# Turning x and the attention output by transposing transfers instead of TensorE transposes

### What is the reference?

```python
def reference(x, ctx_1024, mask, g_xattn, g_ffn, Wq, Wk, Wv, Wo, w_gate, w_up, w_down):
    x = x + jnp.tanh(g_xattn[0]) * _L0_xattn_ref(_layernorm(x, axis=-1), ctx_1024, ctx_1024, mask, Wq, Wk, Wv, Wo)
    x = x + jnp.tanh(g_ffn[0]) * _L0_ffn_ref(_layernorm(x, axis=-1), w_gate, w_up, w_down)
    return x

# inside _L0_xattn_ref: softmax(q k^T / sqrt(32), masked) v for each head, then Wo
# inside _L0_ffn_ref:   _bitlinear(silu(_bitlinear(x, w_gate)) * _bitlinear(x, w_up), w_down)
def _act_quant(x):
    scale = 127.0 / jnp.clip(jnp.max(jnp.abs(x), axis=-1, keepdims=True), 1e-05)
    return jnp.clip(jnp.round(x * scale), -128.0, 127.0) / scale
```

### What does the change do?

The halves are split first, in token rows: ScalarE writes the high part from SBUF, VectorE the low part beside it, and one transposing transfer on SyncE's queue turns both into the tile that the matmuls read. There are four such transfers a group for x (128 x 1024 fp16) and eight for the attention output (128 x 512 fp16). The transposes on TensorE and the identity in fp32 are gone. The lists of all engines are written anew (the loop's for TensorE and SyncE are shown), and the four output and query banks are numbered through WB. Small tiles change places in SBUF to make room.

```diff
 TENSOR_ORDER = """
-    F:xq00 A:q00 F:xq10 A:q10 A:q20 A:q30 A:s00 F:gu00 A:s01 F:gu01 A:s10 A:s11 F:gu02 A:s20 A:s21 F:gu03 A:s30
+    F:xq00 F:xq10 A:q00 A:q10 A:q20 A:q30 A:s00 F:gu00 A:s01 A:s10 F:gu01 A:s11 F:gu02 A:s20 A:s21 F:gu03 A:s30
     A:s31 F:xq20 F:xq30 F:gu10 F:gu11 A:mT00 F:gu12 F:gu13 F:hT00 A:sc00 A:sc01 A:sc02 F:down00 A:sc03 A:sc04
-    F:gu20 F:gu21 A:sc10 A:sc11 A:pv00 F:gu22 A:pv01 F:gu23 A:pv02 F:hT10 A:sc12 A:pv03 A:sc13 A:sc14 A:aT00
-    F:down10 A:aT10 F:gu30 A:pv10 F:gu31 A:pv11 N:xT00 N:xT10 A:pv12 F:gu32 A:pv13 F:gu33 A:aT20 F:hT20 N:xT20
-    N:xT30 A:aT30 F:down20 A:wo00 A:wo10 F:hT30 A:wo20 F:down30 A:wo30
+    F:gu20 A:sc10 A:sc11 F:gu21 A:pv00 F:gu22 F:gu23 A:pv01 A:sc12 F:hT10 A:sc13 A:sc14 A:pv02 F:down10 A:pv03
+    F:gu30 A:pv10 F:gu31 A:pv11 F:gu32 A:pv12 F:gu33 A:pv13 A:wo00 F:hT20 A:wo10 F:down20 F:hT30 A:wo20 F:down30
+    A:wo30
 """
...
 SYNC_ORDER = """
-    A:qd00 A:qd10 A:qd20 A:qs00 A:qd30 A:kv00 A:m00 A:qs10 F:down00 F:down10 F:down20 A:kv10 A:x00 A:vl00 A:vl10
-    A:vl20 A:vl30 A:vl40 F:down30
+    A:qd00 A:qd10 A:qd20 A:qd30 A:qs00 A:qs10 A:m00 A:kv00 N:tx00 A:ta00 A:ta01 A:ta02 A:ta03 A:ta10 A:ta11
+    F:down00 F:down10 A:kv10 N:tx10 A:vl00 A:ta12 A:vl10 A:ta13 N:tx20 N:tx30 A:vl20 F:down20 A:x00 A:vl30
+    F:down30 A:vl40
 """
...
+            def x_transposed(g, t, _):
+                sp.wait_ge(xl_ready, g * TT + (t + 1))
+                if g:
+                    sp.wait_ge(q_mm, g * KC)
+                sp.dma_start_transpose(xT_parts[:, :, t * P:(t + 1) * P], xh[:, t % 2, :, :].rearrange("p u d -> p (u d)")).then_inc(xT_in[t], 16)
+
+            def a_transposed(g, hf, t):
+                at = TT * hf + t
+                sp.wait_ge(al_ready, g * (2 * TT) + (at + 1))
+                if g:
+                    sp.wait_ge(wo_mm, (g - 1) * TT + (t + 1))
+                sp.dma_start_transpose(aT_parts[:, 4 * hf:4 * hf + 4, t * P:(t + 1) * P],
+                                       ah[:, at % 2, :, :].rearrange("p u d -> p (u d)")).then_inc(aT_in[hf][t], 16)
...
-            def xT(g, t, _):
-                act.wait_ge(xT_mm, g * TT + (t + 1))
-                nc.scalar.activation(xT_hi[:, :, t * P:(t + 1) * P], pb[XBANK[t]][:, :].rearrange("p (c n) -> p c n", c=KC),
-                                     ACT.Copy).then_inc(xT_hi_ready, 1)
+            def x_high(g, t, _):
+                act.wait_ge(xn_ready, g * TT + (t + 1))
+                if t >= 2:
+                    act.wait_ge(xT_in[t - 2], g * 16 + 16)
+                elif not first(g):
+                    act.wait_ge(xT_in[t + 2], g * 16)
+                nc.scalar.activation(xh[:, t % 2, 0, :], xn[:, t % 2, :], ACT.Copy).then_inc(xh_ready, 1)
...
-            def a_high(g, cc, _):
-                act.wait_ge(aT_mm, g * KC + (cc + 1))
-                nc.scalar.activation(aT_hi[:, cc, :], pb[4][:, :], ACT.Copy).then_inc(aT_hi_ready, 1)
+            def a_high(g, hf, t):
+                at = TT * hf + t
+                act.wait_ge(norm_ready, g * (2 * TT) + (at + 1))
+                if at >= 2:
+                    act.wait_ge(aT_in[(at - 2) // TT][(at - 2) % TT], g * 16 + 16)
+                elif not first(g):
+                    act.wait_ge(aT_in[1][at + 2], g * 16)
+                nc.scalar.activation(ah[:, at % 2, 0, :], at32[:, t, :], ACT.Copy).then_inc(ah_ready, 1)
...
-            def a_low(g, cc, _):
-                dve.wait_ge(aT_hi_ready, g * KC + cc + 1)
-                V.tensor_tensor(aT_lo[:, cc, :], pb[4][:, :], aT_hi[:, cc, :], ALU.subtract).then_inc(aT_lo_ready, 1)
+            def a_low(g, hf, t):
+                at = TT * hf + t
+                dve.wait_ge(ah_ready, g * (2 * TT) + (at + 1))
+                V.tensor_tensor(ah[:, at % 2, 1, :], at32[:, t, :], ah[:, at % 2, 0, :], ALU.subtract).then_inc(al_ready, 1)
...
-            def xT(g, t, _):
...
-                for cc in range(KC):
-                    ins = T.transpose(pb[XBANK[t]][:, cc * P:(cc + 1) * P], xn[:, t % 2, cc * P:(cc + 1) * P], ident[:, :])
-                ins.then_inc(xT_mm, 1)
-
             def q(g, cc, _):
                 if cc == 0:
-                    pe.wait_ge(xT_lo_ready, g * TT + TT)
+                    for t in range(TT):
+                        pe.wait_ge(xT_in[t], g * 16 + 16)
...
-            def attn_transpose(g, cc, _):
...
-                for t in range(TT):
-                    ins = T.transpose(pb[4][:, t * P:(t + 1) * P], at32[:, t, (cc % 2) * P:(cc % 2 + 1) * P], ident[:, :])
-                ins.then_inc(aT_mm, 1)
-
             def wo(g, t, _):
+                for hf in range(2):
+                    pe.wait_ge(aT_in[hf][t], g * 16 + 16)
```

More of the change, by code:

```diff
@@ L72 @@
-    A:sc04 F:up20 F:gu20 F:up21 F:gu21 A:sc10 A:sc11 F:gu22 F:hq10 F:up22 F:gu23 F:hT10 A:sc12 A:aT00 A:sc13
-    A:sc14 F:up23 A:aT10 F:up30 F:gu30 F:up31 F:gu31 N:xT00 F:hq20 F:gu32 F:up32 N:xT10 F:gu33 A:aT20 F:hT20
-    N:xT20 F:up33 N:xT30 A:aT30 F:hq30 F:hT30 A:zq00 A:zq10 A:zq20 A:zq30
+    A:q00 A:q10 A:q20 F:xq00 F:xq10 A:q30 F:gu00 F:up00 F:gu01 F:up01 F:up02 F:gu02 F:gu03 F:up03 F:xq20 F:xq30
+    F:gu10 F:up10 F:gu11 F:up11 A:mT00 F:gu12 F:hq00 F:up12 F:gu13 F:hT00 F:up13 A:sc00 A:sc01 N:xh00 A:sc02
@@ L75 @@
+    A:sc03 A:sc04 F:gu20 A:sc10 F:up20 F:gu21 F:up21 F:hq10 F:gu22 F:up22 F:gu23 A:ah00 A:sc11 F:hT10 A:sc12
+    A:ah01 F:up23 A:sc13 A:sc14 A:ah02 F:gu30 N:xh10 A:ah03 F:gu31 F:up30 A:ah10 F:up31 F:hq20 F:up32 A:ah11
+    F:gu32 F:gu33 N:xh20 A:ah12 F:up33 F:hT20 F:hq30 N:xh30 A:ah13 F:hT30 A:zq00 A:zq10 A:zq20 A:zq30
 """
 VECTOR_ORDER = """
-    A:q00 A:q10 N:ln00 A:q20 A:q30 A:s00 F:gu00 A:s01 F:gu01 A:s10 A:s11 F:hm00 A:s20 A:s21 F:gu02 F:gu03 F:hm01
-    A:s30 A:s31 F:gu10 A:mh00 F:hm02 F:hm03 F:hs00 F:gu11 F:gu12 N:xn00 F:gu13 F:hm10 F:down00 F:hm11 F:hm12
@@ L79 @@
[L79 to L82, removed]
+    A:q00 A:q10 N:ln00 A:q20 A:q30 A:s00 F:gu00 A:s01 A:s10 A:s11 F:gu01 F:hm00 A:s20 A:s21 F:gu02 F:gu03 F:hm01
@@ new lines @@
+    A:s30 A:s31 F:gu10 A:mh00 F:hm02 F:hm03 F:hs00 F:gu11 N:xn00 F:gu12 N:xn10 F:hm10 F:gu13 F:hm11 F:down00
+    N:xl00 F:hm12 F:hm13 F:hs10 F:gu20 A:pv00 F:gu21 F:hm20 N:xn20 F:gu22 A:pv01 A:al00 F:gu23 F:hm21 A:al01
+    F:hm22 A:pv02 F:down10 A:al02 A:pv03 F:gu30 A:pv10 A:al03 F:hm23 F:hs20 A:al10 A:pv11 F:gu31 A:pv12 A:al11
+    F:gu32 A:al12 N:xl10 F:gu33 F:hm30 F:hm31 F:hm32 A:pv13 N:xn30 F:hm33 A:wo00 F:hs30 A:wo10 A:st00 F:down20
+    A:al13 A:st10 N:xl20 N:xl30 A:zn00 A:zn10 A:za00 A:wo20 A:za10 F:down30 A:st20 A:wo30 A:st30 A:zn20 A:za20
@@ L83 @@
+    A:zn30 A:za30
 """
 POOL_ORDER = """
-    F:gu00 N:l100 F:gu01 F:gu02 F:gu03 F:gu10 F:gu11 F:gu12 A:sc00 F:gu13 A:sc01 A:sc02 A:sc03 A:sc04 F:gu20
+    N:l100 F:gu00 F:gu01 F:gu02 F:gu03 F:gu10 F:gu11 F:gu12 A:sc00 A:sc01 F:gu13 A:sc02 A:sc03 A:sc04 F:gu20
     A:sc10 F:gu21 A:sc11 F:gu22 A:sc12 A:sc13 A:sc14 F:gu23 F:gu30 F:gu31 F:gu32 F:gu33 A:l200 A:l210 A:l300
@@ L96 @@
-    A:s31 A:mT00 A:sc00 A:sc01 A:sc02 A:sc03 A:sc04 A:sc10 A:sc11 A:sc12 A:pv00 A:pv01 A:sc13 A:pv02 A:sc14
-    N:xT00 A:pv03 A:aT00 N:xT10 A:aT10 A:pv10 N:xT20 A:pv11 A:pv12 N:xT30 A:pv13 A:aT20 A:aT30 A:wo00 A:wo10
-    A:wo20 A:wo30
+    W:km00 W:vm00 A:q00 A:q10 A:q20 A:q30 A:s00 A:s01 A:s10 A:s11 A:s20 A:s21 A:s30 A:s31 A:mT00 A:sc00 A:sc01
+    A:sc02 A:sc03 A:sc04 A:sc10 A:pv00 A:sc11 A:pv01 A:sc12 A:sc13 A:pv02 A:sc14 A:pv03 A:pv10 A:pv11 A:pv12
+    A:pv13 A:wo00 A:wo10 A:wo20 A:wo30
@@ L99 @@
 """
 SCALAR_FIRST = """
[L101 to L104, removed]
+    W:tn00 M:xh00 M:xh10 M:xh20 W:oh00 W:kh00 M:xh30 W:wh00 W:ws00 W:ws01 W:ws02 W:ws03 W:vh00 W:wt00 A:q00
@@ L105 @@
+    A:q10 A:q20 W:wt01 W:ws10 N:xh00 A:q30 W:wt02 W:wt03 W:wh10 W:ws11 W:ws12 N:xh10 A:mT00 W:ws13 A:sc00 A:sc01
+    W:wt10 A:sc02 W:wt11 N:xh20 W:wt12 A:sc03 A:sc04 A:sc10 W:wt13 A:sc11 A:ah00 A:sc12 A:ah01 N:xh30 A:sc13
+    A:sc14 W:ws20 A:ah02 A:ah03 W:ws21 W:ws22 W:ws23 A:ah10 A:ah11 A:ah12 A:ah13 W:wt20 W:wt21 W:wt22 W:wt23
+    A:zq00 A:zq10 A:zq20 A:zq30
 """
 VECTOR_FIRST = """
-    W:hd00 M:ln00 M:xn00 M:xn10 W:km00 W:wx00 W:kp00 M:xn20 W:wp00 M:xT00 M:xn30 W:kc00 M:xT10 W:vm00 W:wl00
@@ L108 @@
[L108 to L112, removed]
@@ L113 @@
-    A:zn00 A:zn10 A:st30 A:za00 A:zn20 A:za10 A:zn30 A:za20 A:za30
+    W:hd00 M:ln00 M:xn00 M:xn10 M:xl00 M:xn20 M:xl10 W:km00 M:xl20 W:wx00 W:kp00 W:wp00 M:xn30 W:kc00 W:es00
+    W:vm00 M:xl30 W:wl00 W:vp00 W:wm00 W:wu00 W:wc00 W:wu01 W:wc01 W:wu02 W:vc00 A:q00 N:ln00 W:wc02 W:wx10
+    A:q10 N:xn00 W:wu03 W:wc03 A:q20 A:q30 A:s00 W:wp10 A:s01 A:s10 A:s11 W:wl10 N:xn10 A:s20 A:s21 A:s30 A:s31
+    A:mh00 N:xl00 N:xn20 N:xl10 W:wm10 W:wu10 W:wc10 W:wu11 W:wc11 W:wu12 W:ys00 W:wc12 W:wu13 W:wc13 A:pv00
@@ L114 @@
+    N:xn30 A:pv01 A:al00 A:al01 A:pv02 A:pv03 A:pv10 N:xl20 A:pv11 A:al02 A:pv12 A:al03 A:pv13 N:xl30 W:wm20
+    A:al10 W:wu20 A:al11 W:wu21 W:wu22 W:wc20 A:al12 W:wc21 A:al13 W:wc22 W:wu23 A:wo00 W:wc23 A:st00 A:wo10
```

(85 more changed lines are left out.)

66 lines of the change are left out of this document (23 added, 43 removed).

### Where does the old version spend its time?

One profiled execution on the slowest core, in us unless ns is written; L12 is line 12 of the kernel. 1 busy time (PEld: TensorE's weight loads), 2 busy tenths in 40 slices (PEclk: granted clock), 3 DMA queues, 4 the chain that ended last, 5 costly groups with the idle time before them and its releaser, 6 DMA issues.

```text
span 1491.1 us, 29273 instructions
## 1 busy us (share of the span) xinstructions
PE 1392.6 (93%) x9088; PEld 742.1 (50%) x9408; DVE 1063.0 (71%) x2513; ACT 974.9 (65%) x1404; POOL 706.1 (47%) x1187
## 2 busy tenths in 40 slices
...
GB/s 297 195 163 57 92 16 95 40 85 51 49 102 14 119 14 91 49 56 79 20 131 14 87 46 82 51 41 101 20 123 15 92 49 56 77 21 64 37 15 29
DMA packets 86885, 105.86 MB, mean 71 GB/s; under 512 B 24366, under 2 KB 58030, under 8 KB 85320
## 3 DMA queue, kind: packets, MB, share of 16 engines
...
## 4 chain that ended last, share of the span: by engine, by line
PE 73%; DVE 11%; ACT 6%; issue 6%; POOL 1%; SPq 1%; DMA 1%; ACTq 0%; DVEq 0%; POOLq 0%
PE bank L1153 22%; PE bank L1175 15%; PE bank L994 7%; PE bank L995 7%; PE bank L996 7%; PE bank L1072 4%; PE bank L1091 2%; PE bank L1164 2%; ACT region L689 2%; PE bank L1103 2%; PE bank L1047 2%; PE bank L1094 1%; ACT up L677 1%; DVE region L942 1%; PE bank L1092 1%
## 5 line engine op out<-in xcount | busy, mean ns | idle before, releaser
L553 POOL TENSOR_TENSOR region<-region,up 128x512 f32<-128x512 f32 x256 | 331.6, 1298 | 353.3 <-DVE region L942 218.0
L1153 PE MATMUL bank<-tern_gate,region 128*128 128x512 fp8e4 x1024 | 264.2, 380 | 5.5 <-DVE region L942 4.7
L1153 PE MATMUL bank<-tern_up,region 128*128 128x512 fp8e4 x1024 | 263.7, 380 | 0.0
L1175 PE MATMUL bank<-tern_down,region 128*128 128x512 fp8e4 x1024 | 231.8, 379 | 11.4 <-ACT region L689 11.4
L544 POOL TENSOR_TENSOR work<-work 124x512 f16<-124x512 f32 x160 | 185.9, 1175 | 100.8 <-ACT work L644 93.3
L942 DVE SCALAR_TENSOR_TENSOR region<-region,bank 128x512 f32<-128x512 f32 x256 | 171.7, 680 | 59.6 <-ACT region L669 59.0
L677 ACT ACTIVATE up<-bank 128x512 f32<-128x512 f32 x256 | 155.1, 606 | 79.7 <-PE bank L1153 79.3
L669 ACT ACTIVATE region<-bank,fs 128x512 f32<-128x512 f32 x256 | 177.0, 692 | 32.2 <-PE bank L1153 30.9
L948 DVE TENSOR_REDUCE hmx<-region 128x1 f32<-128x512 f32 x256 | 167.7, 676 | 5.9 <-POOL region L553 5.9
L681 ACT ACTIVATE region<-region,fs 128x2048 f32<-128x2048 f32 x64 | 128.4, 2006 | 57.1 <-DVE fs L959 57.0
L653 ACT ACTIVATE region<-region,fs 128x512 f32<-128x512 f32 x64 | 46.2, 722 | 180.5 <-DVE fs L935 180.5
(11 more groups left out here) (147 smaller groups left out, 2557.5 us busy)
## 6 DMA issues: line engine op xcount, KB each, us to landing
q_stack<-q_rows SPq DMA_DIRECT2D x96, 256.0 KB, 4.6
...
q_rows<-q SPq DMA_DIRECT2D x64, 256.0 KB, 2.1
out_y<-o SPq DMA_DIRECT2D x64, 256.0 KB, 2.0
q_stack<-mT SPq DMA_DIRECT2D x32, 256.0 KB, 3.9
...
```

The source lines that it names most:

```text
L553: nc.gpsimd.tensor_tensor(ht, ht, up[:, n % 2, :], ALU.mult).then_inc(hmul_ready, 1)
L1153: ins = T.matmul(pb[2 * (n % 2) + w][:, :], xqT[:, k, tok], tern[w][:, k * FF + n * GT:k * FF + (n + 1) * GT], start=(k == 0), stop=(k == ...
L1175: ins = T.matmul(pb[2][:, :], hT[:, t % 2, k, :], tern[2][:, k * GT:(k + 1) * GT], start=(k == 0), stop=(k == FK - 1))
```

### How fast was the old version?

| what | before |
|---|---|
| median of 3 runs | 1491.89 us (1491.0 to 1491.93) |
| profiled execution | 1492.94 us, span 1491.1 us |
| TensorE busy, whole span | 1392.6 us (93%) |
| TensorE busy from 480 to 660 us | 177.73 of 180.00 us, granted clock 1.00 |
| VectorE, ScalarE, GpSimd busy | 71%, 65%, 47% |
| chain that ended last, TensorE's share | 73% |

### What was expected?

The prediction took TensorE to bound the kernel from the second token group on. It summed 1491.9 - 56 (transposes removed) + 9 (new waits) = 1445 us, range 1424 to 1488 us.

### Faster or slower?

Run time went down by 1.8%.

| what | before | after |
|---|---|---|
| median of 4 runs | 1491.91 us (1491.0 to 1493.83) | 1465.38 us (1464.43 to 1467.44) |
| span of the profiled execution | 1491.1 us | 1464.0 us |
| one stage of the loop | 85.25 us | 83.36 us |
| TensorE's waits in a stage (worked out, below) | 2.30 us | 3.95 us |
| VectorE's busy time in a stage | 62.2 us | 66.9 us |

The ratio is 0.9823, with a 95% interval from 0.9807 to 0.9838: 1.8% faster, 26.5 us. A stage is counted from one group's first score product to the next group's. In the profiled executions the fourteen stages of the loop are together 30.6 us shorter: 1.89 us for each of the steady ones, more for the first two and the last. What lies ahead of them is 0.7 us longer, what lies behind them 2.8 us, so the loop holds the whole gain.

What follows compares the result with a forecast made beforehand.

Steps and rivals of the forecast that it cites:

- TensorE bounds the stages, and 32 fp32 transposes of 0.11 us leave it: 3.5 us a stage.: TensorE, from the second token group on: it sets the pace, and removing a group's 32 fp32 transposes saves 3.5 us.
- Sixteen groups make 56 us, nearly all of it on the path.: TensorE over the whole run: removed transposes of sixteen groups total 56 us, nearly all of it shortening the run.
- The transposing transfers are quick enough.: SyncE's queue: attention-output transfers just fit about 6 us of TensorE work, judged by plain q-row loads landing in 4.6 us.
- The opposite case: SyncE's queue: twelve serial transfers of about 8 us need 96 us a group, time near 1640 us; slower overall had 0.20.
- ScalarE and VectorE keep about the same splitting work, and neither is full.: ScalarE and VectorE: splitting into high and low halves stays about the same, now from SBUF, with room on both engines.
- New waits give back 0.5 to 0.6 us a stage, 9 us in all.: Three new waits, for x and the attention output's two halves: 0.5 to 0.6 us a group lost, 9 us in all.

### Why the prediction came out as it did

The kernel became 1.8% faster, 1491.9 to 1465.4 us. The forecast was 1445 us, with a range from 1424 to 1488 us: the direction held, the gain was 26.5 us instead of 47. Of the 20 us that are missing, about 14 are larger waits and about 6 are the two ends of the run. That the range holds the time is owed to its width; what cost most, VectorE's low half, was put at nothing in the sum.

*TensorE bounds the stages, and 32 fp32 transposes of 0.11 us leave it: 3.5 us a stage.* Right, in size too. The stage's work on TensorE, without its waits, went from 82.95 to 79.41 us, 3.54 us less.

*Sixteen groups make 56 us, nearly all of it on the path.* Too large. The fourteen stages of the loop make 49.6 us. At the two ends nothing of the rest appeared: what lies ahead of the loop's stages became 0.7 us longer, what lies behind them 2.8 us.

*The transposing transfers are quick enough.* Right. They land in 2.3 us (128 x 512) and 2.8 us (128 x 1024), medians both, and in the loop the trace shows no wait of TensorE for one of them. The opposite case, twelve transfers of 8 us on SyncE's queue, did not come. The Trainium skill, "Advanced Engine Details and Errata", section X-Bar Transpose (TRN2), states that on this chip transposing transfers are as fast as regular ones. The trace agrees: plain ones of 256 KB land here in 2.0 to 5.2 us, and 128 x 1024 in fp16 are 256 KB as well.

*ScalarE and VectorE keep about the same splitting work, and neither is full.* This is the step that failed, on VectorE. ScalarE's busy time in a stage hardly moved (57.4 to 57.5 us), but VectorE's grew from 62.2 to 66.9 us. Eight short steps for the low half of the attention output took 5.51 us where four took 2.75; for the low half of x it was 3.25 in place of 2.72 us. A 128 x 1 product of the feed-forward's scale, which in the new lists begins inside GpSimd's steps more often, took 2.41 us for four where it took 0.64.

*New waits give back 0.5 to 0.6 us a stage, 9 us in all.* Too small, and put in the wrong place. TensorE's waits grew from 2.30 to 3.95 us a stage, 1.65 us, which is 23 us in fourteen stages. Most of the growth is in waits for VectorE, and none in waits for the transfers.

The main cause of the smaller gain is VectorE's step for the low half of the attention output. In VectorE's ordered list seven of its eight turns in a stage now stand ahead of a later normalisation, as two of four did before; the normalisation frees the bank of the value product (the softmax weights times v); the value products' wait on TensorE grew from 0.25 to 1.08 us a stage. With this step left out and the transfers kept, the stage fell from 83.36 to 81.63 us and the kernel took 1437.6 us. That is 1.73 us a stage, about as much as the waits had grown, and the value products no longer wait; the score products (q times the keys), which did not wait before the change and 0.96 us after it, still wait 0.76. But the step's predecessor of 2.75 us had been there before the change, so the run takes away twice the VectorE work that the change had added there, and not all of the 1.73 us need be the change's own cost. With all of VectorE's low halves out, a scalar operand in the scale's product and the old order of the score products the kernel took 1431.3 us.

Of these 1.73 us, 0.77 were a wait for GpSimd, and these are the change's own. When the same place held a reduction of the same length that does not wait for GpSimd (it leaves the high half in the low half's place), the stage was 82.59 us and the kernel took 1455.3 us. Before, the low half read PSUM and SBUF, and its 64 instructions took 0.68 to 0.69 us without exception; split ahead of the transposing transfer, it reads two SBUF tensors. The rest is the step's length and place, which no run parts. Putting three of the eight steps behind the next normalisation, with all work kept, gave 1459.7 us and a stage of 82.83 us, but these steps then also met GpSimd's less (4.56 in place of 5.51 us a stage).

A part of the wait of the score products has another cause: in the new list those of the first and the second tile follow each other without a gate and up product between them. With the old order of this place the kernel took 1462.6 us, 0.23 us a stage less, though the wait there had fallen by 0.5 us; the other half came back at the next transposes. All lists were written anew with the change, and no run kept the old ones throughout, so what the new order cost or gave elsewhere stays open.
